# A frequency-domain convolution whose transforms are taken over four token phases and four frequency quarters

### What does this kernel compute?

```python
# t: (4, 3136, 128), after attention and a layer norm over channels
for i, frac in enumerate((1, 2, 4, 8)):          # four experts on prefixes of the tokens
    u = t[:, :T // frac]
    Vf = rfft(phi, n=8192)                       # 16 filters
    U_plus, U_minus = irfft(Vf * rfft(u)), irfft(Vf * rfft(u * sgn)) * sgn
    out_i = sum_k s_k * (U_plus_k @ M_plus[i, k] + U_minus_k @ M_minus[i, k])
    out_i += sum_a shift(u, a) @ M_u[i, a]       # three autoregressive taps
t = t + sum_i weight_i * pad(out_i)
```

### What does the change do?

The tokens of a transform are now taken in four phases instead of two, and the frequencies in four quarters instead of two halves. In the forward stage a unit has 8 matmuls of 392 columns where it had 16 (still 8 transposes). VectorE forms sums and differences once more into a tile `halves` (5 operations, `halve`), and GpSimd forms the four quarters from it (7 operations, `unfold`), then stores. In the inverse stage a unit has 16 matmuls of 196 columns where they had 392. GpSimd still forms the first sums and differences, now into `y_half`; VectorE forms the second ones (`fold`, 8 operations of 256 columns), and its additions into `X` become 16 of a quarter of the unit's tokens where they were 8 of a half. VectorE's sums over the experts start before the first unit, their later steps come earlier, the filters are split after the matrices, and the matrices are turned in units 10 to 13 instead of 12 to 15.

```diff
+def spans(q):
+
+    edges = [0] + [-(-(T // f - q) // 16) for f in (8, 4, 2, 1)]
+    return list(zip(edges, edges[1:]))
...
-        table = place_at("table", [FR, 2, FC, 2, HALF], 25088)
-        phi_t = place_at("phi_t", [FR, FC, 2, LPH * K], 31360)
+        table = place_at("table", [FR, 4, FC, 2, QUART], 25088)
+        halves = [place_at(f"halves{s}", [C, 5, 2, QUART], 28224 + 1960 * s) for s in range(2)]
+        phi_t = place_at("phi_t", [FR, FC, 4, LPH * K], 32144)
...
@@ -435,8 +442,25 @@
 
             pool.wait_ge(attn_added, ONE + NCH)
             pool.memset(ar_v[:, :, :, :], 0.0).then_inc(ar_cleared, 1)
+            def unfold(r, rows, out):
+
+                pool.wait_ge(halved, r + 1)
+                a, b, c, d, minus_b = [halves[r % 2][0:rows, i] for i in range(5)]
+                quarter = [out[:, QUART * i:QUART * (i + 1)] for i in range(4)]
+                pool.tensor_tensor(quarter[0].rearrange("p j r -> p r j"), a, c, ALU.add)
+                pool.tensor_tensor(quarter[1][:, :, 0], b[:, 0], d[:, 1], ALU.add)
+                pool.tensor_tensor(quarter[1][:, :, 1], b[:, 1], d[:, 0], ALU.subtract)
+                pool.tensor_tensor(quarter[2][:, :, 0], a[:, 0], c[:, 0], ALU.subtract)
+                pool.tensor_tensor(quarter[2][:, :, 1], c[:, 1], a[:, 1], ALU.subtract)
+                pool.tensor_tensor(quarter[3][:, :, 0], b[:, 0], d[:, 1], ALU.subtract)
+                pool.tensor_tensor(quarter[3][:, :, 1], minus_b[:, 1], d[:, 0], ALU.subtract).then_inc(u_made, 1)
+                pool.wait_ge(u_made, r + 1)
+
+            unfold(0, LPH * K, v_f[:, :, :])
             for n in range(LPH * B):
-                pool.wait_ge(u_made, n + 2)
+                if n >= 2:
+                    pool.wait_ge(u_stored[n % 2], 16 * (n // 2))
+                unfold(n + 1, C, u_f[:, n % 2])
                 pool.dma_start(u_d.ap()[n // B, n % B], u_f[:, n % 2].rearrange("p f r -> p (f r)")).then_inc(u_stored[n % 2], 16)
 
...
@@ -483,11 +507,11 @@
             for n in range(LPH * B):
                 pool.wait_ge(y_loaded[n % 2], 16 * (n // 2 + 1))
                 if n >= 2:
-                    pool.wait_ge(inv_mm, 2 * n - 2)
-                y = y_in[:, n % 2].rearrange("i r h c e -> i r h (c e)")
+                    pool.wait_ge(w_made, n - 1)
+                y = y_in[:, n % 2].rearrange("i r (h k) c e -> i r h (k c e)", h=2)
                 for k, op in enumerate((ALU.add, ALU.subtract)):
-                    last = pool.tensor_tensor(y_w[:, n % 2, k].rearrange("i r c e -> i r (c e)"), y[:, :, 0], y[:, :, 1], op)
-                last.then_inc(w_made, 1)
+                    last = pool.tensor_tensor(y_half[:, n % 2, k].rearrange("i r k n -> i r (k n)"), y[:, :, 0], y[:, :, 1], op)
+                last.then_inc(y_halved, 1)
 
             for b in range(B):
...
+                    o = bank[4 + 2 * (n % 2) + h]
+                    for x in range(4):
+                        mm = pe.transpose(o[0:FR, x * C:(x + 1) * C], tokens[:, n % B, n // B, 2 * h + x // 2, x % 2, :], ident[:, :])
                     mm.then_inc(xt_turned, 1)
 
             def transform(r, rows, left):
 
-                for p in (1, 0):
-                    if r and p:
+                for h in (1, 0):
+                    if r and h:
                         pe.wait_ge(p1_kept, r)
-                    if r and not p:
-                        pe.wait_ge(u_made, r)
-                    for n in range(2):
+                    if r and not h:
+                        pe.wait_ge(halved, r)
+                    for p in (2 * h, 2 * h + 1):
                         for c in range(FC):
-                            mm = pe.matmul(bank[2 * (1 - p) + n][0:rows, 0:HALF], left(p, c), table[:, p, c, n, :],
+                            mm = pe.matmul(bank[p][0:rows, 0:2 * QUART], left(p, c), table[:, p, c].rearrange("i r f -> i (r f)"),
                                            start=(c == 0), stop=(c == FC - 1))
-                    mm.then_inc(p1_mm if p else p0_mm, 1)
+                    mm.then_inc(p1_mm if h else p0_mm, 1)
 
             turn_tokens(0)
...
@@ -734,14 +758,15 @@
             pe.wait_ge(untable_loaded, 16)
             for n in range(LPH * B):
                 pe.wait_ge(w_made, n + 1)
-                for p in range(2):
-                    unit = 2 * n + p
-                    if unit >= 4:
-                        pe.wait_ge(inv_added, unit - 3)
-                    for r in range(2):
-                        for c in range(FC):
-                            mm = pe.matmul(bank[unit % 4][:, 0:HALF], y_w[:, n % 2, p ^ r, r, c, :], untable[:, c, p, r, :],
-                                           start=(r == 0 and c == 0), stop=(r == 1 and c == FC - 1))
+                for h in range(2):
+                    if n >= 2:
+                        pe.wait_ge(inv_added, 2 * n + h - 3)
+                    for p in (2 * h, 2 * h + 1):
+                        for r in range(2):
+                            for c in range(FC):
+                                mm = pe.matmul(bank[2 * (n % 2) + h][:, (p % 2) * QUART:(p % 2 + 1) * QUART],
+                                               y_w[:, n % 2, p, r, c * C:(c + 1) * C], untable[:, c, p, r, :],
+                                               start=(r == 0 and c == 0), stop=(r == 1 and c == FC - 1), skip_group_check=True)
                     mm.then_inc(inv_mm, 1)
...
             def keep_part(r, rows):
 
                 act.wait_ge(p1_mm, r + 1)
                 if r:
-                    act.wait_ge(u_made, r)
+                    act.wait_ge(halved, r)
                 for n in range(2):
-                    last = act.copy(part1[0:rows, n, :], bank[n][0:rows, 0:HALF])
+                    last = act.copy(part1[0:rows, n, :], bank[2 + n][0:rows, 0:2 * QUART])
                 last.then_inc(p1_kept, 1)
...
@@ -933,10 +958,10 @@
                 if n + 1 < LPH * B:
                     keep_tokens(n + 1)
                 keep_part(n + 1, C)
-                if n >= 12:
+                if 10 <= n < 14:
                     act.wait_ge(m_stacked, 16 * 7)
                     act.wait_ge(v_stacked, 16 * 25)
-                    lo = 16 * (n - 12)
+                    lo = 16 * (n - 10)
                     act.copy(M_st[0:64 + ROWS, lo:lo + 16, :],
                              m_rows[0:64 + ROWS, :, lo:lo + 16].rearrange("p d e -> p e d")).then_inc(m_turned_a, 1)
 
...
@@ -1122,16 +1147,19 @@
 
 
             norm(1)
-            def combine(r, rows, out):
+            def halve(r, rows):
 
                 dve.wait_ge(p1_kept, r + 1)
                 dve.wait_ge(p0_mm, r + 1)
-                first = [bank[2 + n][0:rows, 0:HALF] for n in range(2)]
-                second = [part1[0:rows, n, :] for n in range(2)]
-                dve.tensor_tensor(out[:, 0:HALF, 0], first[0], second[0], ALU.add)
-                dve.tensor_tensor(out[:, HALF:, 0], first[0], second[0], ALU.subtract)
-                dve.tensor_tensor(out[:, 0:HALF, 1], first[1], second[1], ALU.add)
-                dve.tensor_tensor(out[:, HALF:, 1], second[1], first[1], ALU.subtract).then_inc(u_made, 1)
+                if r >= 2:
+                    dve.wait_ge(u_made, r - 1)
+                o = [halves[r % 2][0:rows, i].rearrange("p r f -> p (r f)") for i in range(5)]
+                early, late = ([x[0:rows, 0:2 * QUART] for x in (bank[0], bank[1])], [part1[0:rows, n, :] for n in range(2)])
+                dve.tensor_tensor(o[0], early[0], late[0], ALU.add)
+                dve.tensor_tensor(o[1], early[0], late[0], ALU.subtract)
+                dve.tensor_tensor(o[4], late[0], early[0], ALU.subtract)
+                dve.tensor_tensor(o[2], early[1], late[1], ALU.add)
+                dve.tensor_tensor(o[3], early[1], late[1], ALU.subtract).then_inc(halved, 1)
 
             def sum_experts(i):
 
@@ -1148,6 +1176,7 @@
             def largest():
 
                 dve.wait_ge(root_set, 2)
+                dve.wait_ge(u_made, 1)
                 link(dve.memset(nrm[:, 0:1], 0.0))
                 link(dve.tensor_reduce(nrm[0:LPH * K, 2:3], v_f[:, :, :].rearrange("p f r -> p (f r)"), AX.X, ALU.max,
                                        apply_absolute_value=True))
...
@@ -1196,27 +1225,29 @@
                 dve.tensor_copy(M_st[0:64 + ROWS, lo:lo + 16, :],
                                 m_rows[0:64 + ROWS, :, lo:lo + 16].rearrange("p d e -> p e d")).then_inc(m_turned_v, 1)
 
-            combine(0, LPH * K, v_f[:, :, :])
+            sum_experts(0)
+            sum_experts(1)
+            halve(0, LPH * K)
+            sum_experts(2)
             for n in range(LPH * B):
-                if n >= 2:
-                    dve.wait_ge(u_stored[n % 2], 16 * (n // 2))
-                combine(n + 1, C, u_f[:, n % 2])
-                if n < 4:
-                    sum_experts(n)
-                if n == 4:
+                halve(n + 1, C)
+                if n == 0:
```

(132 more changed lines are left out.)

### What does the profiler show before the change?

One profiled execution on the slowest core, in us unless ns is written; L12 is line 12 of the kernel. 1 busy time (PEld: TensorE's weight loads), 2 busy tenths in 40 slices (PEclk: granted clock), 3 DMA queues, 4 the chain that ended last, 5 costly groups with the idle time before them and its releaser, 6 DMA issues.

```text
span 4244.6 us, 156438 instructions
## 1 busy us (share of the span) xinstructions
PE 3786.9 (89%) x65721; PEld 2122.1 (50%) x65721; DVE 1487.1 (35%) x3482; ACT 1533.8 (36%) x5573; POOL 545.6 (13%) x567
## 2 busy tenths in 40 slices
PE   6898988899989999999896888988888988888988
PEld 3565655554668888888552333333333333333333
DVE  5665655655456666666139600000000000000000
ACT  3454444442145555554001332323232333223332
POOL 1000000010023333333422000000000000000000
PEclk9999999999999999999997899999999999999999
DMA  5000000012321111112410000000000000000000
GB/s 90 1 2 17 2 17 17 2 38 106 116 70 31 36 34 34 36 31 58 143 38 0 0 3 8 7 6 8 8 6 8 7 6 8 8 6 8 7 6 9
DMA packets 186401, 109.97 MB, mean 26 GB/s; under 512 B 121968, under 2 KB 173816, under 8 KB 183490
## 3 DMA queue, kind: packets, MB, share of 16 engines
q1 hardware_dynamic: 182956, 88.40, 8.7%
q0 software_dynamic: 2896, 13.64, 0.9%
HBM read 59.13 MB, written 42.14 MB: 24 GB/s over the span
## 4 chain that ended last, share of the span: by engine, by line
PE 70%; ACT 13%; issue 10%; DVE 4%; DMA 2%; SPq 1%; DVEq 0%; POOL 0%; ACTq 0%; POOLq 0%
PE bank L802 20%; ACT WORK L981 12%; PE bank L711 9%; PE bank L694 9%; PE bank L613 8%; PE bank L743 4%; PE bank L675 3%; PE bank L806 3%; PE bank L540 2%; PE bank L626 2%; PE bank L595 2%; PE bank L583 2%; PE bank L602 1%; PE bank L555 1%; PE bank L780 1%
## 5 line engine op out<-in xcount | busy, mean ns | idle before, releaser
L806 PE MATMUL bank<-spread_w 128*32 128x512 f16 x12544 | 1269.4, 386 | 0.0
L802 PEld LDWEIGHTS bank<-WORK,WT 128*32 128x32 f32 x25088 | 501.9, 109 | 1131.1 <-ACT WORK L981 1052.1
L981 ACT ACTIVATE WORK<-bank 128x4 f32<-128x4 f32 x3136 | 545.0, 174 | 1247.8 <-PE bank L802 1247.8
L802 PE MATMUL bank<-WORK,WT 128*32 128x4 f32 x25088 | 778.4, 184 | 209.0 <-issue 48.7
L1314 DVE COPY WORK<-bank 112x512 f32<-112x512 f32 x28 | 19.4, 692 | 1763.4 <-PE bank L790 1763.4
L1228 DVE COPY G<-bank 128x512 f32<-128x512 f32 x784 | 505.1, 686 | 253.3 <-PE bank L694 247.6
L950 ACT COPY G<-bank 128x512 f32<-128x512 f32 x784 | 421.8, 589 | 368.9 <-PE bank L694 368.6
L694 PE MATMUL bank<-V_c,M_st 118*128 118x128 f16 x6272 | 420.9, 220 | 7.2 <-POOL V_c L447 5.8
L711 PE MATMUL bank<-G,E 128*32 128x128 f32 x12544 | 422.5, 276 | 0.5 <-issue 0.5
L694 PEld LDWEIGHTS bank<-V_c,M_st 118*128 118x128 f16 x6272 | 353.0, 98 | 86.0 <-issue 83.0
L806 PEld LDWEIGHTS bank<-spread_w 128*32 128x32 f16 x12544 | 378.5, 100 | 0.0
(11 more groups left out here) (185 smaller groups left out, 3397.0 us busy)
## 6 DMA issues: line engine op xcount, KB each, us to landing
u_freq_d<-u_f POOLq DMA_DIRECT2D x16, 784.0 KB, 4.3
u_in<-u_freq_d SPq DMA_DIRECT2D x49, 256.0 KB, 3.0
y_freq_d<-y_out SPq DMA_DIRECT2D x196, 64.0 KB, 1.6
y_in<-y_freq_d SPq DMA_DIRECT2D x16, 784.0 KB
A<-in_x_dram SPq DMA_DIRECT2D x4, 1568.0 KB, 20.2
x_parked_d<-X SPq DMA_DIRECT2D x4, 1568.0 KB, 5.9
X<-x_parked_d SPq DMA_DIRECT2D x4, 1568.0 KB, 9.1
out_dram<-WORK SPq DMA_DIRECT2D x28, 224.0 KB, 2.5
```

Source lines behind the costliest of these rows:

```text
L802: mm = pe.matmul(bank[s][o:o + C // 4, B * t:B * t + B], WT[:, WV_R, o:o + C // 4], prev, start=False, stop=True, skip_group_check=True)
L806: pe.matmul(bank[6][o:o + C // 4, :], filler[:, o:o + C // 4], filler[:, 0:512], start=True, stop=True, skip_group_check=True)
L981: act.activation(ys[:, s, B * t:B * t + B], bank[s][:, B * t:B * t + B], ACT.Sigmoid).then_inc(y_ready, 1)
```

### How long did it take before?

| | us |
|---|---|
| median of three runs | 4258.96 |
| the profiled execution's own time | 4246.43 |
| its span in the trace | 4244.6 |
| TensorE busy in matmuls over the span | 3786.9 (89%) |
| VectorE busy | 1487.1 (35%) |
| ScalarE busy | 1533.8 (36%) |
| GpSimd busy | 545.6 (13%) |
| first and last matmul start of the forward transforms | 1009.6, 1213.3 |
| first matmul start of the frequency chunks | 1218.38 |
| first and last matmul start of the inverse transforms | 2029.7, 2200.6 |
| busy time of the inverse transforms' 512 matmul records | 171.4 |

### Faster or slower?

The kernel now needs 2.8% more time.

The kernel after takes 4371.12 us (median of four runs, 4362.78 to 4373.94) against 4254.47 us before (also four runs now): a ratio of 1.0275, 95% interval 1.024 to 1.0311. It is slower by 117 us, and 87 us less were forecast.

| us | before | after | difference |
|---|---|---|---|
| start to the first frequency chunk | 1218.4 | 1198.4 | -20.0 |
| frequency chunks, code not touched | 793.5 | 997.4 | +203.9 |
| their end to the last inverse matmul | 188.7 | 140.8 | -47.9 |
| from there to the end of the span | 2044.0 | 2032.7 | -11.3 |
| span | 4244.6 | 4369.3 | +124.7 |

The account below looks back on a forecast made before the run. TensorE was taken to bound both transform stages, with VectorE the inverse limit after the change. Savings of 45 us forward and 42 us inverse, together 87 us, gave 4172 us, range 4140 to 4210.

Parts of the forecast that it names:

- the sum itself: Whole kernel: 45 us less up to the first frequency chunk plus 42 us less in the inverse stage, 87 us less.
- the forward and the inverse transforms: Stages before and after the frequency chunks: halved TensorE columns save 45 us in the forward, 42 us in the inverse.
- The strongest way to the other side: Transforms: VectorE and GpSimd slow each other by half, inverse unit over 11 us, matrices no earlier, about 4265 us; no own chance.
- VectorE alone: Inverse stage: VectorE becomes the limit at 7.6 us a unit, with TensorE at 5.4 to 6.2 and GpSimd 4.7 fitting.
- eight folds: Inverse stage, VectorE: eight operations of 256 columns take about 2.8 us a unit, beside 4.8 us for 16 additions.
- 122 and 5 against 171: Inverse stage: 16 units take 122 us plus some 5 to start, against 171 before: about 42 us less.
- The matrices' way through DRAM: Forward stage: 50.6 us of DRAM traffic from last split to first turn; matrices back near 1130 us, first chunk about 1173.
- 1078: Forward stage, VectorE: experts' sums moved forward, about 65 us of work from 1009 us on, end the last split near 1078.

### Why was the prediction wrong?

The forecast was 4172 us; the kernel took 4371.12.

1. **The step that failed is the sum itself.** It had two terms, the forward and the inverse transforms (45 and 42 us less, "the sum is 87 us"), and took the loop of 49 frequency chunks between them as it was, because no line of it changes. **The main cause of the slowdown is that this loop's TensorE program is fetched anew on every pass**: 216 instruction packets in the loop where the kernel before has 9, 128.7 us of pauses put down to "issue", the granted clock at 0.88 in place of 1.00, and 997.4 us where it took 793.5. The fetch comes from where the loop lies in the program. The change shortens TensorE's program ahead of it by 544 instructions, which moves its beginning from instruction 218 of a block of 256 to instruction 186. With 32 idle instructions put back ahead of it, and nothing else, the kernel took 4179.53 us; with 256, which leave the place within a block as it is, 4367.25 us; and the kernel before, moved to that place, took 4446.55 us against 4250.31. So 204 us were lost outside the transforms, and about 68 gained in them.

2. **The strongest way to the other side was the wrong one.** It was said to be that VectorE and GpSimd slow each other in the transforms until nothing is won. They do so (the first fold operation of an inverse unit takes 1.5 us longer, point 3), but the transforms still won 20 and 48 us. The rows gave no price for the fetch, since the kernel before doesn't show one in this loop: its instruction queue moves 9 packets there. Where in a block a loop begins stands in no row of a profile; it had to be counted in the compiled program.

3. **The inverse stage came out right by two errors that cancel.** VectorE alone was forecast to be the limit, at 7.6 us a unit: 4.8 for 16 additions and 2.8 for eight folds (a term given without a row), with GpSimd's 4.7 fitting beside them. A unit takes 7.45 us, but made up otherwise. The 16 additions take 3.3 us: their records last 4.7 us a unit when added up, close to the forecast, but they overlap on the timeline. The eight folds take 2.8 us, as forecast, where they began just ahead of GpSimd's sums, and there four sums took 11.69 us in place of 9.41; elsewhere the first fold operation of a unit takes 1.92 us in place of 0.42 and ends 0.3 us after the sums. So folds and sums don't run beside each other. GpSimd's 4.67 us and its wait of 2.77 us for the folds follow one another, and the additions are over within the former. VectorE's own work, 3.3 + 2.8 = 6.1 us, is not the limit alone. From the last chunk to the last inverse matmul it takes 140.8 us where it took 188.7: 48 us less for the 42 forecast (whose own terms, 122 and 5 against 171, give 44).

4. **The forward stage was right in its mechanism and mis-sized.** The matrices' way through DRAM was said to set its end, and it does: TensorE waits 43.8 us for it. But the first chunk came 20 us earlier and not 45. The last split ended at 1092.0 us where 1078 was forecast, and the way took 65.8 us where 50.6 had been read. That 50.6 was taken from the wrong event. It was counted from the matrices' split, the last one before, but the queue stacks the filters first and reaches the matrices only after that, so the way hangs on the end of the filters' split, and from there it took 63.4 us in the kernel before too (1120.7 to 1184.1). The change put the filters' split behind the matrices', so it came later than it could. With the filters split first (and the 32 idle instructions) that split ended at 1069.7 us, the matrices came 66.4 us later, the first chunk began at 1177.2 us, 41 earlier than before, and the kernel took 4158.38 us.

5. **Without the fetch the time would have been near the forecast.** With the loop back at its old place the kernel took 4179.53 us, 71 us or 1.7% less than before on the same chip (ratio 0.983, 0.9811 to 0.9849) where 87 were forecast. That doesn't make the forecast right; it shows which term was missing. Of the two that were there, the forward one had been put too high by 25 us and the inverse one too low by 6.

From the inverse stage to the end the kernel after took 11 us less than before (2032.7 against 2044.0 us). The code there is the same. The runs sort by where the loop of the chunks begins in a block: at instruction 218 this stretch took 2044.0, 2044.9 and 2044.1 us (the kernel before, and the kernel after with 32 idle instructions, with either order of the splits); at 186 it took 2032.7, 2029.9 and 2033.4 (the kernel after, the same with 256 idle instructions, and the kernel before moved there); at 154 it took 2029.5 and at 26 2056.7 (the kernel after with 224 and with 96). So it seems to go with the place too; this wasn't tested, and its cause is open.

### What carries over to other kernels?

A change that alters the number of instructions ahead of a long loop can change that loop's time without touching it. When a stage that was not edited gets slower, look at its "issue" idle time, at the granted clock and at the packets of the instruction queue inside that stage: a multiple of the number of passes says that the code is fetched anew, and a few idle instructions ahead of the loop, placed where the engine waits anyway, test and mend it. And a delay read off one trace holds only if it is counted from the event that releases it: when a queue serves two steps in a fixed order, that is the step it serves first, here the filters' split, and not the step that happens to end last.

### What did the runs show of the hardware?

A TensorE loop of 1607 instructions stays on the engine or not by where it begins in a block of 256: of the four places tried it was not refetched at 26 and 218, in every pass at 186, and in about five passes of 24 at 154. A refetch in each pass costs (997.4 - 793.5) / 24 = 8.5 us a pass, of which some 5.5 are pauses and the rest a lower clock after them. The Trainium skill, page "Runtime: NRT & Kernel Launch", section "Instruction fetch mechanics", says that instructions come in blocks of 16 KiB, that TensorE's memory holds 128 KiB or 2048 instructions, and that a taken branch to a target outside the current window of two pages forces a fetch before execution goes on. The packets of 16.4 KB agree with that, and so do the pauses at the loop's head where it is refetched. Where it is kept, the trace differs: the branch back over some 6.3 blocks forces no fetch, 9 packets in all for 24 passes, and there the measurement decides.

Some instructions of VectorE and GpSimd stop one another, and others don't. The filters' split, both of whose tensor inputs are in SBUF, took 6.11 us from 1084.41 us, and ended 1.6 us after the last of these instructions of GpSimd; where it ran with GpSimd free it took 1.84. GpSimd's timeline after:

```profile
1084.52 1.02 POOL L450 TENSOR_TENSOR u_f<-halves 128x392 f32<-128x392 f32 x1
1085.49 0.60 POOL L451 TENSOR_TENSOR u_f<-halves 128x196 f32<-128x196 f32 x1
...
1088.29 0.59 POOL L456 TENSOR_TENSOR u_f<-halves 128x196 f32<-128x196 f32 x1
```

One unit earlier it went the other way as well: while VectorE split the second half of the matrices (2.98 us from 1076.53 us, where the kernel before took 2.35), the two of these instructions that overlap it took much longer:

```profile
1075.45 1.91 POOL L450 TENSOR_TENSOR u_f<-halves 128x392 f32<-128x392 f32 x1 [4.79 <-DVE halves L1162]
1077.33 2.64 POOL L451 TENSOR_TENSOR u_f<-halves 128x196 f32<-128x196 f32 x1
```

VectorE's additions that take one input from PSUM kept 0.55 us beside the same GpSimd work. The Trainium skill, page "GPSIMD Engine Reference", section "Specifications", says that GpSimd's SBUF interfaces are shared with VectorE, with contention from VectorE's instructions that have two SBUF inputs; the trace agrees. The filters' split and the first fold operations ended only when GpSimd's whole string, seven instructions and two, was over.
